# A three-stage kernel's projections: each chunk spread over six rounds, three normalizations and the input of the decay's root moved to ScalarE

## The chip, the cores and the metric

One core of a Trainium2 chip runs the whole program. The metric is the device time of one execution in microseconds (us). Engines are named as in the profile: PE (TensorE matmuls; PEld its weight loads), DVE (VectorE), ACT (ScalarE), POOL (GpSimd) and SP (SyncE, which issues the DMAs).

## What is computed

The input is 16 sequences of 1024 tokens with 256 features. Four blocks follow one another, each on a layer norm of x and added to x:

```python
x = x + rglru(layernorm(x))   # xin = x@W_in+b; gx, ga = sigmoids of xin@W_gx, xin@W_ga
                              # a = exp(-8*ga*softplus(a_param)); h = a*h + sqrt(1-a*a)*gx*xin, by token; h@W_out
x = x + ffn(layernorm(x))     # token shift with mu_r, mu_k; sigmoid(xr@W_r) * (relu(xk@W_k)**2 @ W_v)
x = x + attention(layernorm(x))   # 16 heads of 16, relative positions, softmax
x = x + ffn(layernorm(x))
```

## The kernel before, in words

`project` (L340) does the first two blocks and the attention's q, k and v, and writes them to DRAM; `attend` does the attention; `finish` the last block. They run one after the other. The change is in `project`; `finish` shares the classes `Norm` (L133) and `Ffn` (L194) with it.

`project` cuts the work into 32 chunks of 512 tokens. On every engine a function `body` is unrolled for one round after another, and its order in the code is the order in which that engine works, since engines meet only at semaphores. A chunk goes through three parts. Part A: layer norm `ln1`, W_in, W_gx, W_ga, decay `aa`, root, scan `hh`, W_out. Part B: norm `f`, the mix `f_xk`/`f_xr`, W_k, W_r, square, W_v. Part C: norm `ln3`, Wq, Wk, Wv and a small product `far`. Round u does part A of chunk u, part B of chunk u-1 and part C of chunk u-2, so there are 34 rounds.

A norm has statistics on DVE (`dve_stats`, L149), the inverse root on POOL (`pool_rstd`, L158), and then `dve_apply` (L165): four DVE instructions, (x - mean) * rstd, each on 128 tokens. PE transposes the result (L178), ACT copies it out of PSUM as fp16 (L184) and DVE takes the rest, the low half (L191). A product of two halves is 12 matmuls of 512 columns (`feature_major`, L106) or 24 of 256 (`token_major`, L126): first those of the high half, then those of the low one. The factor under the decay's root is made on DVE: L634 (-a*a) and L637 (1 + that, at least 0); ACT takes the root (L571), whose table load and the load back to Tanh stand around it (L571, L578).

The eight PSUM banks are dealt in pairs: `bank[2:4]` for ln1, W_in and W_ga, `bank[6:8]` for W_gx, W_v and W_out, `bank[4:6]` for norm f, W_k and Wk, and so on; each PE product waits until the last reader of its bank is done. `xb` (x after the first block) has two buffers.

Of the kernel before, what the change touches and what calls it, by code (L numbers as in the profile page):

```python
# [25 lines left out]
P = 128  # L26
# [12 lines left out]
HP = 2  # L39
# [15 lines left out]
TGS = 4  # L55

# [76 lines left out]
class Norm:  # L133


    def __init__(self, m, tag, low=False):
# [5 lines left out]
        self.xn = [m.sb(f"{tag}_xn{c}", [P, NT, D]) for c in range(2)]  # L142
# [21 lines left out]

    def dve_apply(self, dve, u, c, src):  # L165
# [28 lines left out]
class Ffn:  # L194


    def __init__(self, m, tag, tr_banks, banks, v_banks, w):

        self.w, self.tr_banks, self.banks, self.v_banks = w, tr_banks, banks, v_banks
        self.ln = Norm(m, tag)  # L200
# [30 lines left out]
    def dve_mix(self, dve, u, b, c):  # L231
# [75 lines left out]
    def dve_out(self, dve, u, x):  # L307

        for h in range(2):
# [4 lines left out]
                                     ALU.add, ALU.mult).then_inc(self.rv_done, 1)  # L314
        dve.wait_ge(self.rv_done, u * 2 + 2)
# [24 lines left out]
def project(nc, a, scr, nb):  # L340
    with ExitStack() as ctx:
# [23 lines left out]
        xb = [m.sb(f"pj_xb{c}", [P, NT, D]) for c in range(2)]  # L365
# [14 lines left out]
        ln1, ln3 = Norm(m, "ln1", low=True), Norm(m, "ln3", low=True)  # L380
        ffn = Ffn(m, "f1", bank[4:6], bank[4:8], bank[6:8], {"wr": w["ffn_wr"], "wk": w["ffn_wk"], "wv": w["ffn_wv"],
                                       "mu_r": v["mu_r"], "mu_k": v["mu_k"]})
        x_loaded = m.sems("x_loaded0 x_loaded1")
        w_copied, w_split, xin_lo, h_hi, h_lo = m.sems("w_copied w_split xin_lo h_hi h_lo")
        x2_stored = m.sems("x2_stored0 x2_stored1")
        (w_loaded, consts_set, sp_step, decay_set, far_split,
         bias_added, xin_ready, xin_done, gx_ready, gx_done, ga_ready, ga_done, a_done, a2_done, z_done, sq_done,
# [3 lines left out]
             "w_loaded consts_set sp_step decay_set far_split "  # L391
             "bias_added xin_ready xin_done gx_ready gx_done ga_ready ga_done a_done a2_done z_done sq_done "
# [18 lines left out]
        def _(sp):  # L411
# [10 lines left out]
            def body(u, b, c, on, nxt):  # L422
                if on[1]:

                    c1, b1 = 1 - c, b - (1 - c)
                    sp.wait_ge(ffn.x_done, u)
                    sp.dma_start(scr["x2"][b1, c1 * CH:(c1 + 1) * CH, :].rearrange("(t p) d -> p t d", p=P), xb[c1][:])\
                      .then_inc(x2_stored[c1], 16)
                if on[2]:
                    b2, tok = b - 1, c * CH  # L430
                    for hi, lo, lo_done, name, stored in ((qh, ql, ql_done, "q", q_stored),
                                                          (kh, kl, kl_done, "k", k_stored)):

                        sp.wait_ge(lo_done, (u - 2) * NF + NF)
                        for part, src in ((1, lo), (0, hi)):
                            sp.dma_start(scr[name][part, b2, :, tok:tok + CH].rearrange("(f p) t -> p f t", p=P),
                                         src[:]).then_inc(stored, 16)
                    for part, src, done in ((0, fh, fh_done), (1, fl, fl_done)):
                        sp.wait_ge(done, u - 1)
                        for s in range(2):  # L440
                            sp.dma_start(scr["far"][part, s, b2, :, tok:tok + CH], src[s * HEADS:(s + 1) * HEADS, :])\
                              .then_inc(f_stored, 16)
                    sp.wait_ge(vv_done, (u - 2) * 2 + 2)
                    sp.dma_start(dram(scr["v"], b2 * (NPR * P * NTI * HP * VW) + c * (NT * HP * VW),
                                      [[NTI * HP * VW, P], [P * NTI * HP * VW, NPR], [1, NT * HP * VW]]),
                                 vp[:].rearrange("p r t w -> p r (t w)")).then_inc(v_stored, 16)
# [8 lines left out]
            for sem in x2_stored:  # L455
                sp.wait_ge(sem, 16 * nb)
# [4 lines left out]
        def _(pool):  # L461
# [14 lines left out]
            def body(u, b, c, on, nxt):  # L476
                if isinstance(u, int) and u == 0:
                    ln1.pool_rstd(pool, 0, 0, eps, minus_half)
                if on[0]:

                    pool.wait_ge(x_loaded[c], b * 16 + 16)
                    if on[2]:

                        pool.wait_ge(x2_stored[c], b * 16)
                        pool.wait_ge(ln3.norm_done, (u - 1) * NT)
                    pool.tensor_tensor(xb[c][:], xl[c][:], b_out[:].unsqueeze(1).to_broadcast([P, NT, D]), ALU.add)\
                        .then_inc(bias_added, 1)
                if on[1]:
                    ffn.low(pool, u - 1, 0)
                    ffn.low(pool, u - 1, 1)  # L490
                    ffn.pool_square(pool, u - 1)
                if nxt >= 1:
                    ln1.pool_rstd(pool, u + 1, 1 - c, eps, minus_half)
                if on[1]:
                    ffn.low(pool, u - 1, 2)
                if on[0]:
                    pool.wait_ge(h_hi, u + 1)
                    pool.tensor_tensor(h2[:, 1], hh[c][:], h2[:, 0], ALU.subtract).then_inc(h_lo, 1)  # L498
                if on[1]:
# [7 lines left out]
        def _(act):  # L507
# [8 lines left out]
            act.wait_ge(decay_set, 1)  # L516

            def body(u, b, c, on, nxt):
                if on[0]:
                    for o in range(NF):  # L520
                        act.wait_ge(xin_ready, u * NF + o + 1)
                        if o == 0 and on[1]:
                            act.wait_ge(xg_done, u)
                        act.activation(xin2[:, 0, o, :], bank[2 + o][:], ACT.Identity, bias=v["b_in"][:, o:o + 1])\
                           .then_inc(xin_done, 1)
                    for o in range(NF):
                        act.activation(xin[:, o, :], bank[2 + o][:], ACT.Identity, bias=v["b_in"][:, o:o + 1])\
                           .then_inc(xin_done, 1)
                if on[2]:
                    ln3.act_copy(act, u - 2, c, bank[0:2], lt[:, 0])  # L530
                if on[0]:
                    if on[1]:
                        act.wait_ge(h_done, u * NF)
                    for o in range(NF):
                        act.wait_ge(gx_ready, u * NF + o + 1)
                        act.activation(tgx[:, o, :], bank[6 + o][:], ACT.Tanh, bias=v["b_gx"][:, o:o + 1], scale=0.5)\
                           .then_inc(gx_done, 1)
                if on[1]:
                    ffn.act_input(act, u - 1, 1 - c)

                def high(hi, ready, done, bb, stored, bk):

                    for o in range(NF):
                        act.wait_ge(ready, (u - 2) * NF + o + 1)
                        if o == 0:

                            wait_pos(act, stored, (u - 2) * 32)
                        act.activation(hi[:, o, :], bk[o][:], ACT.Identity, bias=bb[:, o:o + 1]).then_inc(done, 1)

                if on[2]:  # L550
                    high(qh, q_ready, qh_done, v["bq"], q_stored, bank[0:2])
                if on[1]:
                    ffn.act_high(act, u - 1, 0)
                    ffn.act_high(act, u - 1, 1)
                if on[0]:
                    for o in range(NF):
                        act.wait_ge(ga_ready, u * NF + o + 1)
                        act.activation(tga[:, o, :], bank[2 + o][:], ACT.Tanh, bias=v["b_ga"][:, o:o + 1], scale=0.5)\
# [935 lines left out]
```

## Time and profile before

| | us |
|---|---|
| median of 3 runs | 6303.85 |
| lowest and highest | 6295.54, 6304.75 |
| the profiled execution | 6308.36 |
| its span in the profile | 6306.6 |
| `project`: first statistics to the first instruction of `attend` | 27.5 to 1488.2 |
| `attend` | 1488.2 to some 5827 |
| `finish` | to 6306.6 |

Over the whole span PE is busy 91%, DVE 74%, ACT 68% and POOL 66%. These shares are means over three stages with different limits; `project` has to be read by itself, and in it one round, whose pattern repeats.

### The profile page before, as it was taken

The page shows a single profiled execution, that of the slowest core. Times are in us where ns is not written, and L with a number is a line of the kernel's source. Part 1 is how long each engine was busy: PE and PEld are TensorE (multiplying, and loading weights), DVE is VectorE, ACT ScalarE, POOL GpSimd, SP SyncE. Part 2 cuts the span into 40 slices and gives each one's busy share as a digit, 9 for nine tenths or more (in the row PEclk, how much of TensorE's full clock was granted, in tenths as well). Part 3 has the DMA queues.
Part 4 walks back from the last instruction along what each step waited for, and adds up shares of the span by engine and source line. Part 5 has one row for each costly group of instructions (what it writes and reads, how often), then busy time and mean ns, then how long its engine had stood idle before and what let it go on. Part 6 is the DMA issues. An engine that isn't in the chain of part 4 may idle for free. (4 is left out here: it accounts for less than half of the span.)

```text
span 6306.6 us, 148338 instructions
## 1 busy us (share of the span) xinstructions
PE 5711.6 (91%) x58240; PEld 3139.5 (50%) x58240; DVE 4653.1 (74%) x7917; ACT 4259.2 (68%) x7858; POOL 4189.3 (66%) x4596
## 2 busy tenths in 40 slices
PE   5888888886999999999999999999999999999677
PEld 3444444442555555555555555555555555554445
DVE  6888888885767766676767677667777677775999
ACT  4545455552777777777777777777777777776454
POOL 3444444444888888888888888888888888885111
PEclk9888898986999999999999999999999999999888
DMA  1221222225777777777777777777777777774332
GB/s 54 64 82 62 82 63 81 72 69 157 216 221 220 217 223 221 219 222 222 221 218 220 223 220 220 221 222 220 219 220 221 220 220 222 222 217 148 123 111 87
DMA packets 835630, 1101.26 MB, mean 175 GB/s; under 512 B 69937, under 2 KB 780661, under 8 KB 834933
## 3 DMA queue, kind: packets, MB, share of 16 engines
q1 hardware_dynamic: 834932, 1091.77, 56.8%
q8 instruction: 461, 7.55, 0.5%
q14 instruction: 237, 1.93, 0.1%
HBM read 568.20 MB, written 523.23 MB: 173 GB/s over the span
## 5 line engine op out<-in xcount | busy, mean ns | idle before, releaser
L1075 DVE TENSOR_REDUCE at_mx_sb<-at_mx 128x1 f32<-128x512 f32 x4096 | 2634.0, 685 | 1153.1 <-PE at_mx L1151 1152.9
L997 ACT ACTIVATE at_p<-at_st 128x512 f32<-128x512 f32 x4096 | 2226.2, 596 | 425.7 <-PE at_st L1121 395.3
L972 POOL TENSOR_TENSOR at_pos<-at_win,at_one 128x384 f16<-128x384 f32 x2048 | 1697.3, 829 | 626.3 <-DMA at_win<-scr_tab 623.4
L974 POOL TENSOR_TENSOR at_pos<-at_win,at_pos 128x384 f16<-128x384 f32 x2048 | 1882.4, 919 | 160.7
L991 ACT ACTIVATE at_tab<-at_tab_bank 128x384 f32<-128x384 f32 x2048 | 1008.8, 493 | 628.8 <-PE at_tab_bank L1163 599.4
L1185 PE MATMUL at_o<-at_p,at_v 128*32 128x256 f32 x16384 | 1309.0, 391 | 0.2
L1138 PE MATMUL at_mx<-at_k,at_q 55*128 55x128 f16 (+3 forms) x6912 | 1029.2, 292 | 2.1 <-DVE at_mx_sb L1075 0.9
L1110 PE MATMUL at_st<-at_q,at_k 55*128 55x512 f16 (+3 forms) x6912 | 1017.4, 295 | 0.8 <-ACT at_p L997 0.2
L1121 PE MATMUL at_st<-at_ident_h,at_pos 128*128 128x128 f16 x11264 | 967.0, 219 | 0.0
L1121 PEld LDWEIGHTS at_st<-at_ident_h,at_pos 128*128 128x128 f16 x11264 | 737.2, 98 | 75.1 <-issue 57.2
L1163 PE MATMUL at_tab_bank<-at_wt,at_q 51*128 51x384 f16 x2048 | 675.9, 330 | 92.8 <-DMA at_q<-scr_far 29.8
L1110 PEld LDWEIGHTS at_st<-at_q,at_k 55*128 55x128 f16 x6912 | 365.2, 94 | 752.8 <-issue 424.3
L1151 PE MATMUL at_mx<-at_pos,at_ident_h 128*128 128x128 f16 (+1 forms) x4096 | 669.6, 245 | 1.5 <-POOL at_pos L974 1.5
L1138 PEld LDWEIGHTS at_mx<-at_k,at_q 55*128 55x128 f16 x6912 | 461.2, 94 | 117.3 <-DVE at_mx_sb L1075 9.1
L1151 PEld LDWEIGHTS at_mx<-at_pos,at_ident_h 128*128 128x128 f16 x4096 | 232.9, 97 | 516.7 <-issue 464.4
L1185 PEld LDWEIGHTS at_o<-at_p,at_v 128*32 128x32 f32 x16384 | 322.4, 108 | 209.4 <-issue 0.6
L1163 PEld LDWEIGHTS at_tab_bank<-at_wt,at_q 51*128 51x128 f16 x2048 | 191.9, 94 | 368.1 <-ACT at_tab L991 175.0
L1055 DVE TENSOR_TENSOR at_q<-at_tab_bank,at_q 128x512 f16<-128x512 f32 x256 | 177.1, 692 | 133.3 <-PE at_tab_bank L1171 133.3
L161 POOL TENSOR_TENSOR f_ve<-f_mv,fi_eps 128x4 f32<-128x4 f32 x32 | 28.7, 896 | 364.1 <-DVE f_mv L156 364.1
L262 POOL TENSOR_TENSOR f_xk<-f_xk 128x1024 f16<-128x1024 f32 x32 | 68.2, 2132 | 298.9 <-ACT f_xk L253 298.9
L126 PE MATMUL fi_bank<-fi_ffn_wv,f_ka 128*128 128x256 f16 x768 | 114.2, 308 | 109.7 <-DVE f_ka L262 97.0
L498 POOL TENSOR_TENSOR pj_h<-pj_h 128x1024 f16<-128x1024 f32 x32 | 68.1, 2129 | 186.8 <-ACT pj_h L576 186.8
(185 smaller groups left out, 6415.5 us busy)
## 6 DMA issues: line engine op xcount, KB each, us to landing
scr_tab<-at_tab SPq DMA_DIRECT2D x1024, 384.0 KB, 3.5
at_win<-scr_tab SPq DMA_DIRECT2D x1024, 384.0 KB, 4.2
at_k<-scr_k SPq DMA_DIRECT2D x768, 64.0 KB, 2.9
scr_v<-pj_vp SPq DMA_DIRECT2D x32, 1024.0 KB, 5.3
at_v<-scr_v SPq DMA_DIRECT2D x128, 256.0 KB, 3.1
pj_xl<-in_x SPq DMA_DIRECT2D x32, 512.0 KB, 6.2
scr_x<-pj_xb SPq DMA_DIRECT2D x32, 512.0 KB, 3.0
at_q<-scr_q SPq DMA_DIRECT2D x256, 64.0 KB
```

Source lines behind the costliest of these rows:

```text
L972: pool.tensor_tensor(part[:, 0:TW], src[:], one[:].to_broadcast([P, TW]), ALU.mult).then_inc(tab_hi, 1)
L974: pool.tensor_tensor(part[:, LO:WW], src[:], part[:, 0:TW], ALU.subtract).then_inc(tab_lo, 1)
L991: act.activation(tab[c % TGS][:, u % HP, :], tab_bank[:, 0:TW], ACT.Identity).then_inc(tab_taken, 1)
L997: act.activation(pt[s % PTS][:, hh * CH:(hh + 1) * CH], st[unit(n, s, hh) % RING][:], ACT.Exp)\
L1055: dve.tensor_tensor(row, tab_bank[:], row, ALU.add).then_inc(mrow_set, 1)
L1075: dve.tensor_reduce(mx[i // NT][:, kh, hh * NT + i % NT:hh * NT + i % NT + 1], mx_bank[unit(p, w, hh) % RING][:], AX_X, ALU.max, negate=True)\
L1110: pe.matmul(st[b % RING][:, ta * P:tb * P].rearrange("p (t c) -> p t c", c=P), k[r0:r0 + ROWS, v, jt * P:(jt + 1) * P], tiles(q, r0)[:, ha ...
L1121: mm = pe.matmul(st[unit(n, s, hh) % RING][:, col:col + P], pos[n % NSL][:, i, hh, x + w0:x + w0 + P], ident_h[:], start=False, stop=(x == ...
L1138: pe.matmul(mx_bank[b % RING][:, ta * P:tb * P].rearrange("p (t c) -> p t c", c=P), q[r0:r0 + ROWS, i * P:(i + 1) * P], tiles(k, r0, v)[:, ...
L1151: mm = pe.matmul(mx_bank[unit(n, w, hh) % RING][:, c0:c0 + len(js) * P].rearrange("p (t c) -> p t c", c=P), ident_h[:], pos[n % NSL][:, i, ...
L1163: pe.matmul(tab_bank[:, 0:TW], qs[n % NQ][r0:r1, i * P:(i + 1) * P], wt[r0:r1, :], start=True, stop=True)\
L1185: mm = pe.matmul(o_bank[r0:r0 + VW, half * 2 * P:(half + 1) * 2 * P], vs[n % NSL][:, jt, hh * VW:(hh + 1) * VW], pt[x % PTS][:, hh * CH + ...
```

## The change

A chunk now goes through six rounds: part A in rounds r and r+1 (A0, A1), B in r+1 to r+3 (B1 to B3), C in r+3 to r+5 (C3 to C5), so there are 37 rounds. Each engine has a new order within a round. `ln1`, `f` and `ln3` in `project` are applied on ACT: DVE makes one small `shift` = -mean*rstd, ACT does x*rstd + shift, into one buffer `xn` in place of two. Square and Relu on ACT make the factor under the root. Banks are named one by one, and each PE product waits for the last user of its bank that a round has (`last`). `xb` has five buffers. In `finish`, `dve_out` is split into `dve_gate` and `dve_out`, called one behind the other, and `dve_mix` waits for `lo_done` ahead of `f_xk` too.

```diff
+XB = 5
 class Norm:
+    def dve_shift(self, dve, u, c):
+        dve.wait_ge(self.rstd_done, u * 2 + 2)
+        dve.scalar_tensor_tensor(self.shift[c][:], self.mv[c][:, :, 0], -1.0, self.rstd[c][:], ALU.mult, ALU.mult)\
+           .then_inc(self.shift_done, 1)
+    def act_apply(self, act, u, c, src):
+        act.wait_ge(self.shift_done, u + 1)
+        for t in range(NT):
+            act.activation(self.xn[0][:, t, :], src[:, t, :], ACT.Identity, bias=self.shift[c][:, t:t + 1],
+                           scale=self.rstd[c][:, t:t + 1]).then_inc(self.norm_done, 1)
...
         for dst, mu in ((self.xk, self.w["mu_k"]), (self.xr, self.w["mu_r"])):
-            if dst is self.xr:
-                wait_pos(dve, self.lo_done, u * 2)
+            wait_pos(dve, self.lo_done, u * 2)
...
-        xb = [m.sb(f"pj_xb{c}", [P, NT, D]) for c in range(2)]
+        xb = [m.sb(f"pj_xb{i}", [P, NT, D]) for i in range(XB)]
...
+        A0, A1, B1, B2, B3, C3, C4, C5 = 0, 1, 1, 2, 3, 3, 4, 5
         def rounds(eng, body):
-            for u in range(nu + 2):
-                body(u, u // 2, u % 2, (u < nu, 0 < u <= nu, u > 1), nu - 1 - u)
+            for r in range(nu + C5):
+                body(r, lambda lag: 0 <= r - lag < nu)
...
         def _(act):
...
+                    for o in range(NF):
+                        act.activation(aa[:, o, :], tga[:, o, :], ACT.Exp, bias=decay[:, o:o + 1],
+                                       scale=decay[:, o:o + 1]).then_inc(z_done, 1)
+                    act.wait_ge(z_done, r * ZD + NF)
+                    act.activation(zz[:], aa[:], ACT.Square).then_inc(z_done, 1)
+                    act.wait_ge(z_done, r * ZD + NF + 1)
+                    act.activation(zz[:], zz[:], ACT.Relu, bias=1.0, scale=-1.0).then_inc(z_done, 1)
...
         def _(dve):
...
-                    dve.scalar_tensor_tensor(zz[:], aa[:], -1.0, aa[:], ALU.mult, ALU.mult).then_inc(a2_done, 1)
-                    dve.wait_ge(a2_done, u + 1)
-                    dve.tensor_scalar(zz[:], zz[:], 1.0, 0.0, ALU.add, ALU.max).then_inc(z_done, 1)
...
```

On ACT, before, from the root on (names: `pj_zz` under the root, `pj_h` the scan, `pj_lnt` ln1's transpose, `pj_fh` the small product, `f_tr` the gate's tanh, `f_ka` the square):

```order
L571 ACT_TABLE_LOAD
L571 ACTIVATE pj_zz<-pj_zz 128x1024
L548 ACTIVATE pj_kh<-pj_bank,pj_bk 128x512 x2
L576 ACTIVATE pj_h<-pj_h 128x1024
L578 ACT_TABLE_LOAD
L578 ACTIVATE pj_fetch<-pj_eps 128x1
L184 ACTIVATE pj_lnt<-pj_bank 128x512 x2
L584 ACTIVATE pj_fh<-pj_bank,pj_bfar 32x512
L524 ACTIVATE pj_xin<-pj_bank,pj_b_in 128x512 x2
```

The same stretch of a full round in the change:

```order
L561 ACT_TABLE_LOAD
L561 ACTIVATE pj_fetch<-pj_eps 128x1
L201 ACTIVATE f_xt<-pj_bank 128x512 x2
L269 ACTIVATE f_ka<-f_ka 128x1024
L305 ACTIVATE f_tr<-pj_bank 128x512 x2
L554 ACTIVATE pj_kh<-pj_bank,pj_bk 128x512 x2
L179 ACTIVATE ln_xn<-pj_xl,ln_shift,ln_rstd 128x256 x3
L576 ACTIVATE pj_fh<-pj_bank,pj_bfar 32x512
L201 ACTIVATE pj_lnt<-pj_bank 128x512 x2
L583 ACTIVATE pj_h<-pj_h 128x1024
L179 ACTIVATE ln_xn<-pj_xb,ln_shift,ln_rstd 128x256 x3
L589 ACTIVATE pj_xin<-pj_bank,pj_b_in 128x512 x2
```

The root and both table loads now open the round, the work of older chunks stands between them and ln1, and the applications of ln1 and ln3 (x3 and one more ahead of it, four each) stand in the line.

On PE, before, from W_out to W_ga (a row is a whole product):

```order
L126 MATMUL pj_bank<-pj_W_out,pj_h 128x256 x24
L106 MATMUL pj_bank<-pj_lnt,pj_W_in 128x512 x12
L178 MATMUL pj_bank<-pj_ident,ln_xn 128x128 x8
L106 MATMUL pj_bank<-pj_xin,pj_W_gx 128x512 x12
L178 MATMUL pj_bank<-pj_ident,f_xn 128x128 x8
L106 MATMUL pj_bank<-pj_lt,pj_Wq 128x512 x12
L106 MATMUL pj_bank<-pj_xin,pj_W_ga 128x512 x12
```

In the change, from ln1's transposes to those of norm f, behind which the next round begins:

```order
L195 MATMUL pj_bank<-pj_ident,ln_xn 128x128 x8
L127 MATMUL pj_bank<-pj_ffn_wv,f_ka 128x256 x24
L107 MATMUL pj_bank<-pj_lnt,pj_W_in 128x512 x12
L127 MATMUL pj_bank<-pj_W_out,pj_h 128x256 x24
L195 MATMUL pj_bank<-pj_ident,ln_xn 128x128 x8
L107 MATMUL pj_bank<-pj_xin,pj_W_ga 128x512 x12
L107 MATMUL pj_bank<-pj_xin,pj_W_gx 128x512 x12
L107 MATMUL pj_bank<-f_xk,pj_ffn_wk 128x512 x12
L107 MATMUL pj_bank<-pj_lt,pj_Wq 128x512 x12
L195 MATMUL pj_bank<-pj_ident,f_xn 128x128 x8
```

Between a set of transposes and the product that reads their copy there now stands at least one product of another chunk.

## Rows read from the trace of the kernel before

**Rows 1.** Busy time by stretch: us, PE, PEld, DVE, ACT, POOL, granted clock, DMA share, GB/s.

```profile
27.50:1488.20 1460.70, 1162.84 (x6400) 674.47 (x6400) 1186.86 (x2209) 725.97 (x1073) 595.34 (x417) 0.89 0.22 70
1488.20:5827.00 4338.80, 4207.08 (x49664) 2234.94 (x49664) 3009.49 (x4889) 3289.69 (x6400) 3510.90 (x4102) 0.99 0.72 217
297.30:1406.50 1109.20, 907.67 (x5001) 527.00 (x5000) 929.87 (x1726) 565.72 (x837) 467.70 (x325) 0.88 0.23 73
```

**Rows 2.** Timeline of DVE: start, us, operation, count, idle before and its releaser.

```profile
705.17 1.68 DVE L634 SCALAR_TENSOR_TENSOR pj_zz<-pj_aa 128x1024 f32<-128x1024 f32 x1 [3.77 <-ACT pj_aa L563]
...
749.58 1.68 DVE L634 SCALAR_TENSOR_TENSOR pj_zz<-pj_aa 128x1024 f32<-128x1024 f32 x1 [3.75 <-ACT pj_aa L563]
```

**Rows 3.** Waits of DVE, 297.3 to 1406.5: us in total, times, longest.

```profile
DVE pj_zz L634 <- ACT pj_aa L563: 93.9, 25, 3.8
DVE ln_xn L169 <- POOL ln_rstd L163: 35.3, 25, 1.4
```

**Rows 4.** Groups by line, to 1600 us: busy us, mean ns of one, idle before.

```profile
L169 DVE TENSOR_SCALAR f_xn<-pj_xb,f_mv,f_rstd 128x256 f32<-128x256 f32 x128 | 104.5, 875 | 36.8 <-POOL f_rstd L163 36.8
L169 DVE TENSOR_SCALAR ln_xn<-pj_xl,ln_mv,ln_rstd 128x256 f32<-128x256 f32 x128 | 100.2, 842 | 45.2 <-POOL ln_rstd L163 45.2
L634 DVE SCALAR_TENSOR_TENSOR pj_zz<-pj_aa 128x1024 f32<-128x1024 f32 x32 | 53.3, 1666 | 118.2 <-ACT pj_aa L563 118.2
L637 DVE TENSOR_SCALAR pj_zz<-pj_zz 128x1024 f32<-128x1024 f32 x32 | 44.5, 1391 | 1.1
L169 DVE TENSOR_SCALAR ln_xn<-pj_xb,ln_mv,ln_rstd 128x256 f32<-128x256 f32 x128 | 43.6, 395 | 1.4 <-POOL ln_rstd L163 1.4
```

**Rows 5.** Timeline of DVE at the start: a small scalar_tensor_tensor.

```profile
17.42 0.16 DVE L593 SCALAR_TENSOR_TENSOR pj_sp<-pj_a_param 128x2 f32<-128x2 f32 x1 [17.42 <-DMA pj_ident<-in_ident]
```

**Rows 6.** Group of ACT by line, to 1600 us.

```profile
L563 ACT ACTIVATE pj_aa<-pj_tga,pj_sp 128x512 f32<-128x512 f32 x64 | 48.6, 806 | 1.1
```

**Rows 7.** Timeline of ACT, two stretches.

```profile
20.59 0.61 ACT L326 ACTIVATE pj_W_in<-pj_W_in 128x512 f16<-128x512 f32 x1
...
21.10 0.61 ACT L326 ACTIVATE pj_W_gx<-pj_W_gx 128x512 f16<-128x512 f32 x1
...
718.29 1.06 ACT L576 ACTIVATE pj_h<-pj_h 128x1024 f16<-128x1024 f32 x1 [4.47 <-DVE pj_h L651]
...
720.76 1.07 ACT L184 ACTIVATE pj_lnt<-pj_bank 128x512 f16<-128x512 f32 x2
721.72 0.66 ACT L584 ACTIVATE pj_fh<-pj_bank,pj_bfar 32x512 f16<-32x512 f32 x1
```

**Rows 8.** Timeline of PE at the full clock.

```profile
702.09 2.75 PE L106 MATMUL pj_bank<-f_xk,pj_ffn_wk 128*128 128x512 f16 x12
704.68 2.78 PE L126 MATMUL pj_bank<-pj_ffn_wr,f_xr 128*128 128x256 f16 x24
...
714.68 1.09 PE L178 MATMUL pj_bank<-pj_ident,ln_xn 128*128 128x128 f32 x8
715.70 0.39 PE L747 MATMUL pj_bank<-pj_qh,pj_far_h 128*32 128x512 f16 x1
```

**Rows 9.** Timeline of PE, two places where it waited.

```profile
728.97 1.45 PE L178 MATMUL pj_bank<-pj_ident,ln_xn 128*128 128x128 f32 x8 [2.20 <-DVE ln_xn L169]
...
737.71 1.97 PE L178 MATMUL pj_bank<-pj_ident,f_xn 128*128 128x128 f32 x8 [3.37 <-DVE f_xn L169]
```

**Rows 10.** Busy time by stretch, 2 us behind the second of those places.

```profile
738.00:740.00 2.00, 2.00 (x10) 1.66 (x9) 1.98 (x3) 0.89 (x2) 0.00 (x0) 0.50 0.00 0
```

**Rows 11.** Timeline: the first chunk, then the last chunk's root and the next stage.

```profile
27.52 1.39 DVE L152 BATCH_NORM_STATS2 ln_stats<-pj_xl 128x6 f32<-128x256 f32 x4
...
52.23 1.28 ACT L571 ACT_TABLE_LOAD   x1
...
1420.30 1.28 ACT L571 ACT_TABLE_LOAD   x1
...
1488.17 0.42 POOL L956 MEMSET at_w<- 128x384 f32 x1 [22.10 <-POOLq L341]
```

More of the change, by code:

```diff
@@ L420, in _ @@
             load_x(0, 1)
[L422 to L444, printed above, removed]
@@ new lines, in body @@
+                if on(C5):
+                    store("k", u, kh, kl, kl_done, k_stored)
+                    for part, src, done in ((0, fh, fh_done), (1, fl, fl_done)):
+                        sp.wait_ge(done, u + 1)
+                        for x in range(2):
+                            sp.dma_start(scr["far"][part, x, u // 2, :, u % 2 * CH:u % 2 * CH + CH],
+                                         src[x * HEADS:(x + 1) * HEADS, :]).then_inc(f_stored, 16)
+                if on(B3):
+                    u = r - B3
+                    sp.wait_ge(ffn.x_done, u + 1)
+                    wait_pos(sp, x2_stored, u * 16)
+                    sp.dma_start(scr["x2"][u // 2, u % 2 * CH:u % 2 * CH + CH, :].rearrange("(t p) d -> p t d", p=P),
+                                 xb[u % XB][:]).then_inc(x2_stored, 16)
@@ L515, in _, with high @@
             act.wait_ge(consts_set, 8)
-            act.wait_ge(decay_set, 1)
-            def body(u, b, c, on, nxt):
-                if on[0]:
+            act.wait_ge(sp_step, 5)
+            def high(u, hi, ready, done, bb, stored, bk):
+                for o in range(NF):
+                    act.wait_ge(ready, u * NF + o + 1)
+                    if o == 0:
+                        wait_pos(act, stored, u * 32)
+                    act.activation(hi[:, o, :], bk[o][:], ACT.Identity, bias=bb[:, o:o + 1]).then_inc(done, 1)
@@ L520, in body @@
                     for o in range(NF):
[L521 to L524, printed above, removed]
+                        act.wait_ge(xin_ready, r * NF + o + 1)
+                        act.activation(xin2[:, 0, o, :], in_banks[o][:], ACT.Identity, bias=v["b_in"][:, o:o + 1])\
@@ L525, in body @@
                            .then_inc(xin_done, 1)
+                    wait_pos(act, xg_done, r)
                     for o in range(NF):
-                        act.activation(xin[:, o, :], bank[2 + o][:], ACT.Identity, bias=v["b_in"][:, o:o + 1])\
+                        act.activation(xin[:, o, :], in_banks[o][:], ACT.Identity, bias=v["b_in"][:, o:o + 1])\
                            .then_inc(xin_done, 1)
-                if on[2]:
-                    ln3.act_copy(act, u - 2, c, bank[0:2], lt[:, 0])
@@ L531, in body @@
-                if on[0]:
-                    if on[1]:
-                        act.wait_ge(h_done, u * NF)
-                    for o in range(NF):
[L535 to L558, printed above, removed]
+                if on(B2):
+                    ffn.act_high(act, r - B2, 0)
+                    ffn.act_high(act, r - B2, 1)
@@ L586, in _ @@
-            ln1.act_copy(act, 0, 0, bank[2:4], lnt[:, 0])
+                                       scale=decay[:, o:o + 1]).then_inc(z_done, 1)
[3 more added lines that the diff above has]
+                    act.activation(zz[:], zz[:], ACT.Relu, bias=1.0, scale=-1.0).then_inc(z_done, 1)
+                    for o in range(NF):
+                        act.wait_ge(gx_ready, r * NF + o + 1)
+                        act.activation(tgx[:, o, :], gx_banks[o][:], ACT.Tanh, bias=v["b_gx"][:, o:o + 1], scale=0.5)\
+                           .then_inc(gx_done, 1)
@@ L687, in _ @@
+                if on(A0):
+                    dve.wait_ge(gx_done, r * NF + NF)
+                    dve.scalar_tensor_tensor(tgx[:], tgx[:], 1.0, xin[:], ALU.add, ALU.mult).then_inc(xg_done, 1)
+                if on(C3):
+                    ln3.dve_shift(dve, r - C3, (r - C3) % 2)
             dve.wait_ge(consts_set, 4)
-            dve.wait_ge(x_loaded[0], 16)
-            ln1.dve_stats(dve, 0, 0, xl[0])
-            ln1.dve_apply(dve, 0, 0, xl[0])
-            ln1.dve_low(dve, 0, bank[2:4], lnt)
@@ new lines, in body @@
+                if on(A0):
+                    feature_major(pe, in_banks, w["W_in"], lnt, xin_ready, lambda o: last(pe, r, *(
+                        ((0, ln1.tr_low, NF, 1),),
+                        ((C5, fl_done, 1, 1), (2, ffn.ln.tr_copied, NF, 1), (1, gx_done, NF, 2)))[o]),
+                        lambda: pe.wait_ge(ln1.tr_low, r * NF + NF), nothing)
+                if on(A1):
+                    u = r - A1
+                    token_major(pe, y_banks, w["W_out"], h2, y_ready, lambda h: last(pe, r, *(
+                        ((0, ln1.tr_low, NF, 2), (5, vv_done, 2, 1), (2, x1_done, 2, 1), (1, ln1.tr_low, NF, 2)),
+                        ((C5, kl_done, NF, 2), (3, ffn.k_done, NF, 2), (2, x1_done, 2, 2)))[h]),
+                        lambda: pe.wait_ge(h_hi, u + 1), lambda: pe.wait_ge(h_lo, u + 1))
```

367 lines of the change are left out of this document (205 added, 162 removed).

## The prediction

> **What bounds the kernel now.** I read the stretches first. `project` has 1460.7 of the 6306.6 us, `attend` 4338.8 [rows 1], and the change touches only `project`, apart from two edits in `finish`. The page's shares of busy time are therefore of no use; one round of `project` has to be looked at. From one L634 to the next it is 749.58 - 705.17 = 44.4 us [rows 2], and the third stretch of [rows 1], 25 rounds, gives the same, 1109.2 / 25 = 44.4. By that row a round holds 929.87 / 25 = 37.2 us of DVE, 36.3 of PE, 22.6 of ACT and 18.7 of POOL.
>
> DVE comes nearest to the round, yet it is idle for 7.2 us of it, and the reader should see where: before L634, where it waits 3.8 us for the decay from ACT, and before the applications of the norms, where it waits for POOL's root [rows 3]. PE waits in its turn for DVE: for ln3's application and for norm f's, 2.20 and 3.37 us [rows 9]. So no engine is full. A chunk's own chain goes DVE, POOL, DVE, PE, ACT, DVE, PE, and where three chunks cannot fill the holes each engine waits in turn; DVE's 37.2 us make the holes dear. PE pays twice: behind its gaps the granted clock falls, to 0.50 in the stretch shown [rows 10], which is the lower of its two levels (1.2 for 2.4 GHz), and it is 0.88 over the 25 rounds [rows 1].
>
> **What leaves DVE.** The three groups L169 and L634, L637 have 104.5 + 100.2 + 43.6 + 53.3 + 44.5 = 346.1 us for 32 chunks, 10.8 a round [rows 4]. Two of the groups take 875 and 842 ns for what the third does in 395; that excess goes with them. Three `shift` instructions come in, nearest to the small one of 0.16 us [rows 5]: 0.5 a round. DVE: 37.2 - 10.8 + 0.5 = 26.9.
>
> **What comes to ACT.** Twelve applications a round (three norms, four each), 128x256 with a scale and a bias taken from tiles. No row of before shows one. A copy of 512 columns out of SBUF has 0.61 us, one of 1024 has 1.06 [rows 7], so 256 have 0.61 - 0.22 = 0.39; two copies in a row start 0.51 apart and not 0.61 [rows 7], so 0.29 in a row; and the Exp of 512 columns with scale and bias from tiles has 0.806 [rows 6], 0.19 above the copy. Together 0.48, with the end of each four 6.0 a round. The bounds are 0.29 (the tiles cost nothing) and 0.81 (no shorter than the row of 512): 3.5 to 9.7. I take 6.0, since it rests on rows for each of its parts. Square and Relu of 1024 columns are nearest to the 1.06 of [rows 7]: 2.1, bounds 1.9 and 2.5. The two table loads a round stay. ACT: 22.6 + 6.0 + 2.1 = 30.7.
>
> **What PE has.** The same matmuls. At the full clock the next product starts 704.68 - 702.09 = 2.59 us later, a set of transposes takes 715.70 - 714.68 = 1.02 [rows 8]; ten products, three sets, and eight matmuls of `far` at 2.59 / 12 = 0.22: 25.9 + 3.1 + 1.7 = 30.7. The 5.6 us above that in the 36.3 of today are the price of the low clock.
>
> **The new round.** ACT and PE have 30.7 us each, DVE 26.9, POOL 18.7: the two first set the end, and the order decides how much they wait. I followed it, with the rows' durations. From the root (both table loads, then the older chunks' tanh and copies) to ln1's application ACT waits for nothing: its inputs were made in the round before or by PE's first products. Then come two waits. (1) Behind ln1's application PE transposes (1.0), does W_v (2.6) and W_in, whose first bank is done after ten of its twelve matmuls (2.2, and 0.2 to arrive): 6.0. ACT has meanwhile `fh` 0.66, a copy of 1.07, `pj_h` 1.06 [rows 7] and ln3's application 2.0, so 4.8: it waits 1.2. (2) From there to W_ga's first bank PE has W_out 2.6, transposes 1.0 and W_ga 2.4, so 6.0. ACT has the four of `xin` (two of 512 in 1.07, so 2.1), the two high halves of 1.06 and a copy of 1.07: 5.3, and waits 0.7. DVE's low half of `xin` is done by then. Afterwards tanh, Exp, Square, Relu, tanh, norm f's application and the last copies find their inputs ready; three of them wait for the one ahead to leave ACT, 0.1 each, 0.3. That is 30.7 + 1.9 + 0.3 = 32.9. PE then idles some 2 us a round, most of it ahead of ln1's transposes, about the gap of 2.20 us behind which its clock fell. W_v and W_in stand right there and on ACT's way, so I add 0.8: of the 5.6 us that today's several gaps cost, about the share of one small gap. **A round of 33.7 us.**
>
> Costed at nothing: DVE's and POOL's new orders (covered by 6.8 and 15 us of slack a round; without it each late instruction would count in full); SP's loads of x, which now stand behind the stores of q and v (each x is asked for two rounds before its use, and the DMA engines are 22% busy [rows 1]); POOL's bias addition, which waits for a store of two rounds ago; `finish`, where `f_xk` waits for work that DVE itself has done long before, and the split of `dve_out` changes no order. The single `xn` buffer is free before it is written again, because ACT copies the transposes out first.
>
> **The sum.** 37 rounds: 27 full ones, five in which the pipeline fills, five in which it drains. The first does part A alone: from 27.52 to the end of the decay, 52.23 [rows 11], are 24.7 us, and Square, Relu and a tanh make it 27.9. The fifth is nearly full, 33.7. The mean, 30.8, five times is 154. Draining begins with the last chunk's root. From there to `attend` it takes 1488.17 - 1420.30 = 67.9 us today [rows 11]; the chain is the same, and I add 7 for what four other chunks leave in the same lines: 75. So `project` ends at 27.5 + 154 + 27 x 33.7 + 75 = 1166 in place of 1488, 322 us earlier. The profiled execution's 6308.4 us become 5986; it stands 4.5 us above the median of the runs, so the median should come to **5982 us**.
>
> **Rivals.**
>
> A, better: PE's products set the end alone, ACT's waits fall into their shadow and the clock holds. The round is then 30.7 and some 0.6 of handing over, 31.3, and 27 x 2.4 = 65 us less: 5917. For it speaks that PE is left with at most three us of idle time; against it that ACT has as much to do as PE and waits for PE in two places.
>
> B: the applications are dearer where they land, as the Exp row of 0.81 us: 12 x 0.33 = 3.9 a round, 105 us more: 6087. For it speaks that no such instruction is in the trace; against it that half the columns should not take the whole time. The Trainium skill (ScalarE: Activation LUTs, Rules for kernel authors) advises VectorE, not ScalarE, for multiplications, additions and relu; the trace bears that out for one instruction (0.395 against my 0.48) but not for the two groups at 0.84 and 0.88 [rows 4]; by that rule alone B would be the case.
>
> C: the clock falls as often as today. PE then keeps its 36.3 us and idles 2.7: 39.0 a round, 143 us more: 6125. For it speaks that a gap of 2.2 us was enough once a round; against it that today has two long gaps and several small ones, 8 us in all, and the new order has one. The Trainium skill (TensorE: Matmul & The Clock Gate, What's actually happening) says that the slow level is the default and that activity releases it; that speaks for fewer slow stretches in a denser round, and here the full clock in `attend`, 0.99 with PE busy 97% [rows 1], agrees.
>
> D: the change does not do what it says: a round stays one chain, because some wait I took as long fulfilled is not. 42 us a round give 27 x 8.3 = 224 us more: 6206.
>
> E, slower than before: the clock stays low through most of a round, since every product waits a little for a bank that is dealt singly. The break-even is a round of (1488.2 - 256.5) / 27 = 45.6 us. PE's 30.7 with 2.7 idle reaches that when 24.4 us of the round are done at half the clock, a granted mean of 0.73 against today's 0.88 [rows 1]. At 48 us a round it would be 65 us slower, 6369. Against it: today's products at full clock follow one another although their banks are shared in the same way.
>
> **How the numbers follow.** Forecast 0.59, A 0.12, B 0.10, C 0.10, D 0.04, E 0.03, and 0.02 that gain and loss cancel within 0.2% (13 us, about what a measurement of this kernel can tell). Faster: 0.95. The range goes from 5910 to 6090: it takes in the forecast with bounds (ACT's parts at their lower bounds, 2.7 less a round, end in A, since PE then sets the end; at the upper in B), and the ends of the pipeline off by some 20 us; C, D, E and the cancelled case, 0.19, stay outside.
>
> **What would show it.** Right: `project` ends near 1166 us; a round is 33 to 34 us, ACT busy over 90% of it and DVE about 80%; the application costs 0.45 to 0.55 us from start to start; ACT's largest waits are for W_in and W_ga; the granted clock is above 0.93; `attend` and `finish` are as long as before. Wrong: an application above 0.7 us (B), a clock at or under 0.88 (C), a wait of several us on one semaphore (D), a round above 37 us for any reason, or ends of the pipeline far from 154 and 75 us.

## The result and the profile after

The changed kernel takes 6120.57 us, the median of 4 runs (6114.85 to 6128.51), beside 6304.3 before (4 runs): ratio 0.971 (95% interval 0.970 to 0.972), 184 us less. The forecast was 5982 with a range of 5910 to 6090: the direction is right, the size is not. The profiled execution took 6114.85, its span is 6112.0.

The stage first, as in [rows 1] and [rows 11]. Timeline of the kernel after: the root's table load of the fifth and of the last chunk, and the first instruction of `attend`.

```profile
186.48 1.28 ACT L559 ACT_TABLE_LOAD   x1
...
1195.91 1.28 ACT L559 ACT_TABLE_LOAD   x1
...
1298.05 0.42 POOL L997 MEMSET at_w<- 128x384 f32 x1 [33.15 <-POOLq L359]
```

`project` ends at 1298.05 in place of 1488.2; I had 1166. Between the two loads lie 27 rounds: (1195.91 - 186.48) / 27 = 37.39 us each, predicted 33.7, so 99.5 us of the miss. The fill, counted from 27.5 as in the prediction, took 159.0 (predicted 154), the drain 102.1 (predicted 75). 99.5 + 5.0 + 27.1 = 131.6, which is the whole miss of the stage. The other two stages take 6112.0 - 1298.05 = 4814 us, 4818 before: within 0.1%, as forecast. The rest of the 139 us is mostly the step from the profiled execution to the median, which lies 5.7 us above it here and lay 4.5 below it before.

Busy time by stretch, kernel after (columns of [rows 1]):

```profile
200.00:1000.00 800.00, 718.88 (x4290) 457.30 (x4288) 735.23 (x1242) 642.73 (x1016) 445.35 (x277) 0.91 0.28 88
...
1195.91:1298.00 102.09, 80.95 (x491) 48.58 (x489) 62.35 (x117) 47.70 (x78) 29.27 (x21) 0.92 0.37 122
```

The first row is 800 / 37.39 = 21.4 rounds. One round holds 33.6 us of PE, 34.4 of DVE, 30.0 of ACT, 20.8 of POOL. ACT is as predicted (30.7). DVE is not: 34.4 in place of 26.9, although its instructions are the ones I counted, 1242 / 21.4 = 58 a round. So they last longer. The clock is 0.91, predicted above 0.93.

Which, the timeline says. One round of the kernel after, rows of DVE, POOL, ACT and PE in order of time:

```profile
710.56 1.21 DVE L666 SCALAR_TENSOR_TENSOR pj_tgx<-pj_zz,pj_tgx 128x1024 f32<-128x1024 f32 x1
710.68 3.31 POOL L515 TENSOR_TENSOR pj_xb<-pj_xl,pj_b_out 128x1024 f32<-128x1024 f32 x1
...
711.81 6.26 DVE L671 TENSOR_TENSOR_SCAN pj_h<-pj_aa,pj_tgx 128x512 f32<-128x512 f32 x2
...
713.95 3.04 POOL L278 TENSOR_TENSOR f_ka<-f_ka 128x1024 f16<-128x1024 f32 x1
...
717.99 0.13 DVE L172 SCALAR_TENSOR_TENSOR ln_shift<-ln_mv,ln_rstd 128x4 f32<-128x4 f32 x1
...
718.16 2.07 ACT L179 ACTIVATE ln_xn<-pj_xl,ln_shift,ln_rstd 128x256 f32<-128x256 f32 x4 [2.35 <-DVE ln_shift L172]
...
720.28 1.97 PE L195 MATMUL pj_bank<-pj_ident,ln_xn 128*128 128x128 f32 x8 [3.81 <-ACT ln_xn L179]
...
722.04 4.78 PE L127 MATMUL pj_bank<-pj_ffn_wv,f_ka 128*128 128x256 f16 x24
...
729.02 1.26 ACT L589 ACTIVATE pj_xin<-pj_bank,pj_b_in 128x512 f16<-128x512 f32 x2 [3.23 <-PE pj_bank L107]
...
738.00 2.14 POOL L278 TENSOR_TENSOR f_xr<-f_xr 128x1024 f16<-128x1024 f32 x1
738.11 2.04 DVE L172 SCALAR_TENSOR_TENSOR f_shift<-f_mv,f_rstd 128x4 f32<-128x4 f32 x1
```

The last two rows are the plainest: `f_shift` is an instruction of four columns; its sister at 717.99 takes 0.13 us, but here it takes 2.04 and ends when POOL's instruction ends (738.00 + 2.14 = 740.14, and 738.11 + 2.04 = 740.15). The same reads off the scans. POOL's bias addition `pj_xb` waits at first for DVE's L666 and then runs until 713.99; the first scan, begun at 711.81, can go only then. POOL's `f_ka` waits for that scan, and the second scan for `f_ka`. Two scans take 6.26 us. The description ahead of the prediction says that engines meet only at semaphores; here two of them meet without one, and the wait shows as a longer duration and not as idle time.

Tile `pj_h` on DVE (ns: minimum/median/maximum), kernel before and then the kernel after:

```profile
L651 DVE TENSOR_TENSOR_SCAN pj_h<-pj_aa,pj_tgx x32: 1197/1212/1225, 59.9 to 1382.6; 128x512 f32<-128x512 f32 x32
```

```profile
L671 DVE TENSOR_TENSOR_SCAN pj_h<-pj_aa,pj_tgx x32: 1199/3077/3271, 57.7 to 1165.6; 128x512 f32<-128x512 f32 x32
```

Before, POOL stood still during the scans, and the half of them that the row shows took 1197 to 1225 ns. In the new order the delay goes on through the rows above: ln1's `shift` stands behind them on DVE and is some 3.8 us late, ACT waits 2.35 us, PE 3.81. Behind that gap the transposes take 1.97 us in place of 1.09 and W_v 4.78 in place of 2.78; the clock of 2 us inside W_v:

```profile
722.00:724.00 2.00, 2.00 (x12) 1.40 (x10) 1.77 (x3) 1.74 (x4) 0.09 (x1) 0.50 1.02 247
```

0.50 is the lower of the two levels, as in [rows 10]. So W_in comes late too, and ACT waits 3.23 us for it where I had 1.2. Waits from 300 to 1100 us, kernel after (columns of [rows 3]), show that this happens every round:

```profile
PE pj_bank L195 <- ACT ln_xn L179: 83.8, 22, 3.8
ACT pj_xin L589 <- PE pj_bank L107: 67.6, 21, 3.2
...
ACT ln_xn L179 <- DVE ln_shift L172: 52.5, 22, 2.4
```

The kernel before had it already, in rows that I had not looked at. Timeline of DVE and POOL there:

```profile
711.38 2.13 POOL L262 TENSOR_TENSOR f_ka<-f_ka 128x1024 f16<-128x1024 f32 x1
711.44 3.18 DVE L169 TENSOR_SCALAR ln_xn<-pj_xl,ln_mv,ln_rstd 128x256 f32<-128x256 f32 x4 [1.41 <-POOL ln_rstd L163]
...
727.55 1.36 DVE L169 TENSOR_SCALAR ln_xn<-pj_xb,ln_mv,ln_rstd 128x256 f32<-128x256 f32 x4
...
734.19 2.34 POOL L486 TENSOR_TENSOR pj_xb<-pj_xl,pj_b_out 128x1024 f32<-128x1024 f32 x1
734.26 3.39 DVE L169 TENSOR_SCALAR f_xn<-pj_xb,f_mv,f_rstd 128x256 f32<-128x256 f32 x4 [1.18 <-POOL f_rstd L163]
```

The norm that has POOL idle takes 1.36 us for its four instructions. The two that begin just behind a POOL instruction take what is left of that, 2.07 and 2.27 us, and then another 1.1.

The theory to test, "exclusion": a DVE instruction of this kind (scan, `shift`, application) and a POOL instruction never work at once; whoever comes second stands until the other's whole instruction is over. Not every DVE instruction is of this kind: in the kernel after, a set of statistics (`ln_stats`) takes 1.39 us at 702.53, with POOL idle, and 1.39 at 707.54, with POOL at work until 708.60. The Trainium skill (SBUF — State Buffer, SBUF: two separate sides) says that these two engines share one pair of ports, and that it is an exclusive lock and not a split of the bandwidth; the two rows at 738 agree to 0.01 us. The runs below test the exclusion; that it is a matter of ports no run shows. The rivals: the scans are slow for a reason of their own, ACT's fullness sets the round, or the clock alone costs the difference.

### The profile page after: what moved, and what is told of

The parts are those of the page before. It is cut to its first block and busy times, and to the rows that moved or that the text cites. A ratio compares the mean times of both kernels' runs of the same rounds, so it can differ in the third digit from the quotient of the medians.

```text
span 6112.0 us, 148685 instructions
## 1 busy us (share of the span) xinstructions
PE 5630.2 (92%) x58240; PEld 3146.2 (51%) x58240; DVE 4551.4 (74%) x7565; ACT 4499.7 (74%) x8306; POOL 4249.5 (70%) x4596
## 5 line engine op out<-in xcount | busy, mean ns | idle before, releaser
L195 PE MATMUL pj_bank<-pj_ident,ln_xn 128*128 128x128 f32 x512 | 95.4, 348 | 180.6 <-ACT ln_xn L179 180.6
L521 POOL TENSOR_TENSOR pj_h<-pj_h 128x1024 f16<-128x1024 f32 x32 | 89.7, 2804 | 213.5 <-ACT pj_h L583 213.5
```

## The experiments

**1. The scans without POOL beside them.** POOL waits for both scans before its bias addition, the same instructions otherwise.

```diff
+                    if on(A1):
+                        pool.wait_ge(h_done, (r - A1) * NF + NF)
                     pool.tensor_tensor(xb[r % XB][:], xl[r % 2][:], b_out[:].unsqueeze(1).to_broadcast([P, NT, D]), ALU.add)\
...
```

> GpSimd waits for the scans of its round before it adds the bias to xb, and so stands still while they run; nothing else differs from the changed kernel. Port theory (a scan and a GpSimd instruction never work at the same time, so each scan waits for a whole one): scans come back from 3.08 to about 1.2 us, ScalarE's wait of 2.35 us for ln1's shift goes, TensorE's gap ahead of ln1's transposes shrinks from 3.8 to some 1.5 us and W_v no longer runs at the low clock; a round goes from 37.4 to about 33.1 us, 27 of them 115 us, about 6000 us in all. Clock theory (the round is long because TensorE's clock falls, whatever the scans do): scans get shorter but the round stays above 36.5 us, over 6095 us in all. Busy theory (VectorE has too much to do since the change): as the clock theory, with VectorE's busy time still at 34 us a round.

Measured: 5968.63 us, ratio to before 0.947 (0.945 to 0.948), 152 us less than the change. Busy time, tile `pj_h`, and the waits from 300 to 1000 us:

```profile
200.00:1000.00 800.00, 766.64 (x4957) 486.85 (x4956) 751.95 (x1444) 741.17 (x1180) 501.04 (x325) 1.00 0.32 101
```

```profile
L673 DVE TENSOR_TENSOR_SCAN pj_h<-pj_aa,pj_tgx x24: 1198/1212/1227, 248.3 to 958.8; 128x512 f32<-128x512 f32 x24
```

```profile
POOL pj_xb L517 <- DVE pj_h L673: 80.6, 22, 3.7
...
ACT pj_xin L591 <- PE pj_bank L107: 25.8, 21, 1.2
...
ACT pj_tga L606 <- PE pj_bank L107: 16.7, 21, 0.8
```

The scans are back at 1212 ns, the clock stays at 1.00, the wait for `shift` is gone, and a round is 32.25 us. A wait of 3.7 us that is added makes the round 5.1 us shorter. So exclusion holds: the data of the scans and the work of ACT are the same, so neither made them long. The total is 31 us better than I had expected of it.

**2. Half of it.** The same hold one instruction later, behind the bias addition, so that one scan has POOL beside it and one has not.

```diff
                         .then_inc(bias_added, 1)
+                if on(A1):
+                    pool.wait_ge(h_done, (r - A1) * NF + NF)
                 if on(B3):
                     ffn.low(pool, r - B3, 2)
```

> The hold of the first experiment one POOL instruction later: behind the bias addition, ahead of the square's low half. One scan then still stands beside a POOL instruction, the other is free. If DVE and POOL exclude each other for whole instructions: the first scan lasts some 3.3 us (until the bias addition is over), the second 1.2, both together about 4.5 to 4.7 in place of 6.26 and 2.46; ln1's shift comes 1.6 us earlier than in the change, PE's gap ahead of ln1's transposes is 2.2 us in place of 3.8, the round at most 35.8 and about 34.2 if the clock holds behind the shorter gap: 6015 to 6070. If the scans are long for another reason (their own data, ACT's traffic), they stay at 3.1 each and the held square makes W_v later: 6115 to 6140.

Measured: 6036.73 us, 0.957 (0.956 to 0.959), a mean round of 34.28. Timeline of this kernel, two successive rounds:

```profile
705.66 3.31 POOL L515 TENSOR_TENSOR pj_xb<-pj_xl,pj_b_out 128x1024 f32<-128x1024 f32 x1
...
706.79 4.44 DVE L673 TENSOR_TENSOR_SCAN pj_h<-pj_aa,pj_h,pj_tgx 128x512 f32<-128x512 f32 x2
...
713.45 1.09 PE L195 MATMUL pj_bank<-pj_ident,ln_xn 128*128 128x128 f32 x8 [2.01 <-ACT ln_xn L179]
...
747.29 1.97 PE L195 MATMUL pj_bank<-pj_ident,ln_xn 128*128 128x128 f32 x8 [2.88 <-ACT ln_xn L179]
```

4.44 us for both scans, just under the 4.5 to 4.7 expected: the long one follows the neighbour, not the data. Most rounds alternate: behind a gap of 2.01 us the transposes take 1.09, behind one of 2.88 they take 1.97, at the lower level. The first kind of round here is 33.0 us, the second 35.4.

**3. The delay without the slow clock.** In the change, 14 matmuls on constants fill PE's gap ahead of ln1's transposes; nobody reads them.

```diff
...
+                    for i in range(14):
+                        pe.matmul(ln1_banks[0][:], w["W_in"][:, 0, 0, 0:P], w["W_gx"][:, 0].rearrange("p f d -> p (f d)"),
+                                  start=True, stop=True, skip_group_check=True)
```

> The changed kernel, scans still colliding, with 14 matmuls of constant operands on TensorE ahead of ln1's transposes, into a bank that the transposes then overwrite: 3.0 of the 3.8 us gap is filled with work that nobody reads. If the low clock behind the gap is part of the price: transposes back at 1.1 us and W_v at 2.8 in place of 1.97 and 4.78, the wait for the shift stays: a round of 34.5 us in place of 37.4, 6040 us. If the clock only follows the wait and costs nothing by itself: 6120 us.

Measured: 6068.61 us, 0.964 (0.962 to 0.965); clock 1.00 from 200 to 1000 us, a round of 35.69. Timeline:

```profile
734.71 1.09 PE L195 MATMUL pj_bank<-pj_ident,ln_xn 128*128 128x128 f32 x8 [1.63 <-ACT ln_xn L179]
735.64 2.78 PE L127 MATMUL pj_bank<-pj_ffn_wv,f_ka 128*128 128x256 f16 x24
```

So of the 152 us that the collision costs (against experiment 1), some 52 are the clock, and 100 the lateness itself. I had expected 28 us more of the clock.

**4. `shift` ahead of the scans** on DVE; nothing else is moved.

```diff
+                if on(A0):
+                    ln1.dve_shift(dve, r, r % 2)
...
-                if on(A0):
-                    ln1.dve_shift(dve, r, r % 2)
```

> VectorE makes ln1's shift ahead of the scans in place of behind them; the scans still collide with GpSimd. Port theory: the long scans only hurt because ln1's shift stands behind them: scans stay near 3.08 us, ScalarE's wait for the shift goes, TensorE's gap falls to about 1.5 us; a round of some 33.5 to 34.5 us, 6010 to 6040 us in all. If it is the scans' result that is late (h for W_out), or VectorE's busy time: no gain, 6120 us.

Measured: 6036.59 us, 0.957 (0.956 to 0.959): in the range given, but not in the way given, since the scans did not stay at 3.08 us each. Timeline of POOL and DVE in this kernel:

```profile
704.01 2.35 POOL L515 TENSOR_TENSOR pj_xb<-pj_xl,pj_b_out 128x1024 f32<-128x1024 f32 x1
...
704.08 2.31 DVE L172 SCALAR_TENSOR_TENSOR ln_shift<-ln_mv,ln_rstd 128x4 f32<-128x4 f32 x1
...
707.55 4.21 DVE L673 TENSOR_TENSOR_SCAN pj_h<-pj_aa,pj_h,pj_tgx 128x512 f32<-128x512 f32 x2
```

`shift` now stands beside POOL's bias addition and pays in place of one scan: it takes 2.31 us and ends with its neighbour (704.08 + 2.31 = 706.39, 704.01 + 2.35 = 706.36), and the two scans take 4.21 us in place of 6.26. This is exclusion once more, on another pair. The run is 84 us better than the change and 68 worse than experiment 1; since two things changed at once, it does not show what long scans alone cost.

**5. PE's order instead.** W_v ahead of ln1's transposes, so that PE has work in the gap; then that with the hold of experiment 1.

```diff
-                if on(A0):
-                    ln1.pe_transpose(pe, r, r % 2, ln1_banks, ident, lambda f: last(pe, r, *(
...
                 if on(B3):
...
+                if on(A0):
+                    ln1.pe_transpose(pe, r, r % 2, ln1_banks, ident, lambda f: last(pe, r, *(
...
```

> TensorE does W_v ahead of ln1's transposes in place of behind them; VectorE and GpSimd are as in the changed kernel, scans still collide. Port theory: the wait of ScalarE for the shift (2.35 us) stays, but W_v fills TensorE's gap and no longer stands between ln1's application and W_in: ScalarE's wait for W_in, 3.2 us, falls to under 0.5; a round of about 34.5 us, some 6040 us in all; scans still 3.08. Clock theory: the same or better, since the gap of 3.8 us shrinks to 1.3: the granted clock rises above 0.96 over the stage and the round falls to 33 us or less. Busy theory: no change, 6120 us.

> Both edits. Port theory: both waits of ScalarE go, 2.35 and some 3 us: a round of about 32 us, 5975 us in all. Clock theory: no more than the second edit alone. Busy theory: no change against the changed kernel.

Measured: 6088.37 us, 0.966 (0.964 to 0.967), and 6081.82 us, 0.965 (0.963 to 0.966). Two misses of mine, by 48 and 107 us. Alone, the swap still gains 32 us on the change. With the hold the clock stays at 1.00, but the round is 36.2 us, 4 longer than without the swap. PE's waits there, from 300 to 1000 us:

```profile
PE pj_bank L107 <- DVE pj_lnt L208: 31.5, 20, 1.6
...
PE pj_bank L127 <- POOL f_ka L278: 30.1, 20, 1.6
...
PE pj_bank L107 <- DVE pj_xin L701: 21.0, 19, 1.1
```

W_v waits for `f_ka`, which POOL now makes later. W_in waits for the low half of ln1's copy, since no product stands between it and the transposes any more. W_ga waits for `pj_xin`. With the scans free, the short gap is the cheaper of the two. In the swap alone the clock is 0.95, and it falls behind shorter gaps than those above:

```profile
710.29 1.09 PE L195 MATMUL pj_bank<-pj_ident,ln_xn 128*128 128x128 f32 x8 [0.83 <-ACT ln_xn L179]
712.96 4.37 PE L107 MATMUL pj_bank<-pj_lnt,pj_W_in 128*128 128x512 f16 x12 [1.58 <-DVE pj_lnt L208]
```

**6. Only the norms moved.** Order of the kernel before, the three norms of `project` applied on ACT.

```diff
...
-                    ffn.ln.dve_apply(dve, u - 1, 1 - c, xb[1 - c])
+                    ffn.ln.dve_shift(dve, u - 1, 1 - c)
...
+                    ffn.ln.act_apply(act, u - 1, 1 - c, xb[1 - c])
...
```

> The kernel before with one part of the change alone: its order, rounds and banks stay, the three norms are applied on ScalarE (the decay's two instructions stay on VectorE). If the order does the work: VectorE loses some 7.8 us a round, but each application stays a link of the same chain, and 2.1 us on ScalarE takes the place of 1.4 to 3.4 on VectorE: a round of 41 to 43 us in place of 44.4, 6195 to 6255 us in all. If relief of VectorE does it: a round of 38 us or less, under 6110 us.

Measured: 6312.66 us (10 runs), 1.0016 (1.0006 to 1.0025): no gain, a plain miss. Busy time in the stretch of [rows 1]:

```profile
297.30:1406.50 1109.20, 868.30 (x5001) 517.54 (x5000) 846.22 (x1502) 711.91 (x1138) 467.51 (x325) 0.92 0.23 73
```

PE has 1.6 us a round less than before, and DVE 3.3, not the 7.8 that I had expected. Two of the three `shift` say why; timeline of DVE:

```profile
717.62 2.08 DVE L171 SCALAR_TENSOR_TENSOR ln_shift<-ln_mv,ln_rstd 128x4 f32<-128x4 f32 x1 [1.41 <-POOL ln_rstd L166]
...
738.13 2.30 DVE L171 SCALAR_TENSOR_TENSOR f_shift<-f_mv,f_rstd 128x4 f32<-128x4 f32 x1 [1.18 <-POOL f_rstd L166]
```

They stand where the slow applications stood before, beside the same POOL instructions, and pay the same wait, and ACT's application comes behind them. The round is 44.4 as before; that each chunk is one chain, which now goes through ACT as well, is my reading and no run tests it.

**7. Only the order.** Experiment 1 with the norms back on DVE.

```diff
-                    ln1.dve_shift(dve, r, r % 2)
+                    ln1.dve_apply(dve, r, r % 2, xl[r % 2])
```

(and likewise for the other two; `act_apply` goes)

> The held version (GpSimd waits for the scans) with the three norms applied on VectorE again, four instructions where the shift stood; order, banks and the decay's path as changed. Port theory: twelve more VectorE instructions a round that cannot work beside a GpSimd one, 4.8 us and more of them: a round of 36 to 39 us in place of 32.3, 6070 to 6150 us. Busy theory (ScalarE's busy time alone sets the round of the held version): ScalarE has 6 us less and TensorE's 31 us set the end: 5935 us.

Measured: 6160.92 us, 0.978 (0.976 to 0.979): 192 us worse than experiment 1, and 11 outside the range given. DVE is busy for 766 of the 800 us from 200 to 1000 us. Its groups there:

```profile
L186 DVE TENSOR_SCALAR ln_xn<-pj_xl,ln_mv,ln_rstd 128x256 f32<-128x256 f32 x80 | 103.8, 1358 | 0.0
L186 DVE TENSOR_SCALAR f_xn<-pj_xb,f_mv,f_rstd 128x256 f32<-128x256 f32 x80 | 62.8, 844 | 0.0
L186 DVE TENSOR_SCALAR ln_xn<-pj_xb,ln_mv,ln_rstd 128x256 f32<-128x256 f32 x80 | 56.3, 762 | 23.6 <-POOL ln_rstd L167 23.6
```

All three groups are above the 395 ns of the third group in [rows 4], where POOL was idle. The prediction weighed the advice of the Trainium skill (ScalarE: Activation LUTs, Rules for kernel authors) to keep multiplications and additions off ScalarE. With POOL this busy, the runs decide against it in this order.

**8. The factor under the root back on DVE**, with experiment 1 (L634 and L637 of the kernel before in place of Square and Relu).

> The held version with the decay's factor made on VectorE again (two instructions ahead of the gate of x), Square and Relu taken from ScalarE. If ScalarE's busy time sets the round of 32.3 us, 2.1 us less there end in TensorE's 31 us: 5935 us. If what VectorE and GpSimd do one after the other is near the bound as well (some 30 us a round), two more such instructions cost about what ScalarE gains: 5955 to 6000 us.

Measured: 5968.27 us, 0.947 (0.946 to 0.949), a round of 32.47: no difference from experiment 1 in the total (the round is 0.22 us longer, the fill some 6 us shorter). ACT has two instructions less and waits instead, up to 2.1 us a round, for norm f's `shift`. With the hold in place that part of the change is worth nothing, and ACT's sum alone does not set the round.

**9. An attempt at a better version.** Experiment 1 with ACT's copy of `f_ka`'s high half behind ln1's application.

```diff
-                    wait_pos(act, ffn.v_ready, (r - B3) * 2)
-                    ffn.act_high(act, r - B3, 2)
...
+                if on(B3):
+                    wait_pos(act, ffn.v_ready, (r - B3) * 2)
+                    ffn.act_high(act, r - B3, 2)
```

> The hold of the first experiment, and ACT's copy of the square's high half (1.06 us) put behind ln1's application in place of ahead of it. In that experiment ln1's shift was ready before ACT came to it, so the application can start 0.95 us earlier, and with it ln1's transposes, W_v and W_in. If ACT's wait of 1.23 us for W_in is a wait for that chain, it shrinks to some 0.8 or less (W_v's high half now comes 1 us later and W_v may wait for it), and the round falls from 32.3 to 31.8: some 5955. If ACT is simply full, or if W_v then waits for its operand, nothing changes: 5965 to 5975, or more.

Measured: 6026.72 us, 0.956 (0.954 to 0.957), 58 us worse. ln1's application did come first, and still the round is 34.31. Timeline of this kernel, and of experiment 1 at the same place:

```profile
713.33 2.13 POOL L278 TENSOR_TENSOR f_xk<-f_xk 128x1024 f16<-128x1024 f32 x1 [3.29 <-ACT f_xk L269]
...
713.70 2.84 DVE L702 TENSOR_TENSOR pj_xin<-pj_xin 128x1024 f16<-128x1024 f32 x1
...
716.60 1.04 PE L107 MATMUL pj_bank<-pj_xin,pj_W_ga 128*128 128x512 f16 x4 [1.09 <-DVE pj_xin L702]
717.24 1.27 ACT L607 ACTIVATE pj_tga<-pj_bank,pj_b_ga 128x512 f32<-128x512 f32 x2 [2.06 <-PE pj_bank L107]
```

```profile
1004.30 3.23 POOL L278 TENSOR_TENSOR f_xk<-f_xk 128x1024 f16<-128x1024 f32 x1 [3.63 <-ACT f_xk L269]
...
1004.33 1.21 DVE L701 TENSOR_TENSOR pj_xin<-pj_xin 128x1024 f16<-128x1024 f32 x1
```

The same two instructions meet in both. In experiment 1 they start 0.03 us apart and DVE gets through (1.21), although POOL's record begins first, so POOL pays, which has time. Here POOL is 0.37 us ahead and DVE pays 1.6 us, on the way to W_ga. Both are so in every round from 200 to 1000 us: `pj_xin` takes 2.83 to 2.88 us here and 1.21 there. That this is what lengthens the round I read from the rows; no run took this collision away. Experiments 1 and 8, alike, remain the fastest versions that I ran.

## Why the prediction was wrong, point by point

- **The step that failed** is "Costed at nothing: DVE's and POOL's new orders", which it held to be "covered by 6.8 and 15 us of slack a round", and with it the way I followed the order, "with the rows' durations". The scan's 1.21 us is a duration with POOL still. The new order puts POOL's `pj_xb` and `f_ka` beside the scans, and then it is 3.1. Slack does not cover that, since two slacks of engines that exclude each other are not two. The evidence lay in [rows 4]: the same application took 395 ns in one place and 875 in another. I took the excess as a saving and did not ask what made it. Freed of it, in experiment 1, the kernel takes 5968.6 us, 152 less; the forecast was short by 139. That 5968.6 lies so near my 5982 is in part luck: there the 27 rounds are 39 us shorter than I had them, and the drain is 26 longer.
- **The round.** Predicted 33.7, measured 37.39, and 32.25 without the collision. There PE has 766.64 / 24.8 = 30.9 us (predicted 30.7), ACT 29.9 (30.7), and ACT's two waits are 25.8 / 21 = 1.23 and 16.7 / 21 = 0.80, where I had 1.2 and 0.7. I had also added 0.8 for the clock, which then holds. DVE has 30.3 where I had 26.9: the three `shift` alone take 3.2 us a round (2.04, 0.99 and 0.13), for which I had 0.5. These are collisions that remain; ACT no longer waits for a `shift` there.
- **The application on ACT** starts every 0.49 us (four end after 2.07), predicted 0.48; rival B is out.
- **The clock.** Rival C had the right place, behind a gap, but not the origin: the gap is POOL's and DVE's making, and the clock has a third of the collision's price (52 of 152 us). That C's 6125 us lies next to the measured 6120.6 is chance: C gave PE 36.3 us a round and 2.7 idle, and PE has 33.6 and 3.8, while some 27 us of the time are the drain.
- **Rival A** did not come: even in experiment 1 the round is 1.3 us above PE's 30.9.
- **Rival D** comes nearest in kind, and its wait is on no semaphore: it shows as a duration. Of the signs of being wrong, "a round above 37 us for any reason" is the one that came, and the drain with it.
- **The drain.** 75 us, "the chain is the same, and I add 7 for what four other chunks leave in the same lines", was too small: 102.1 us, and 100.7 in experiment 1. The same stretch in the kernel before:

```profile
1420.30:1488.00 67.70, 45.87 (x276) 28.29 (x276) 39.09 (x84) 21.61 (x32) 16.24 (x13) 0.89 0.34 112
```

PE has 80.95 us in the new drain and had 45.87 in the old: with a chunk over six rounds, more work lies behind the last root. The work alone is longer than my 75 us. I read that from the rows; no run changed the drain.

- **The parts.** Norms on ACT gain nothing in the old order (experiment 6) and 192 us in the new one with the hold (experiments 1 and 7); the new order with the hold and without them gains 140 against before; the factor's move gains nothing (8).

## What to carry over

Before an order is followed, look for the same instruction at two durations in the trace: here the long one named a neighbour, and it is the pairs that stand side by side in the new order, not the sums per engine, that have to be costed. Where DVE has such instructions on the path and POOL has time, make POOL wait: here one semaphore wait of 3.7 us brought 152 us. A long gap on PE was paid for twice, by its length and by the clock behind it. Moving W_v into it gained 32 of the 152 us (experiment 5, the swap alone); with the gap already short the same move cost 113 us, since the path then waited for W_v and what stands behind it.

## What the runs showed of the hardware

A DVE instruction of four columns lasted 2.04 us beside a POOL instruction and 0.13 without; a scan of 512 columns 3.08 beside one and 1.21 without. POOL pays as well: in the kernel after, its four columns of `ln_ve` took 1.09 us behind DVE's `pj_tgx` (704.25 + 1.19 = 705.44, 704.42 + 1.09 = 705.51) and 0.20 without. Which of the two engines pays turned on some 0.3 us of order (experiment 9). PE's clock was at the lower level behind gaps of 3.81 and 2.88 us, fell during the transposes behind 2.20 us (1.45 us, [rows 9]), and was at the full level behind 2.01, 1.63 and, in experiment 1, 1.24 us. The length of one gap does not settle it: in experiment 5 the product behind gaps of 0.83 and 1.58 us took 4.37 us in place of 2.75.
